# Front feed-forward stage: the aggregate loaded by SyncE, two tiles a turn, in place of seven loads by ScalarE at the start

### Which function is being tuned?

```python
xn = layernorm(x)
agg = segment_sum(xn[src], dst, num_segments=6250)      # 100000 edges, sorted by dst
gnn = relu(xn @ self_w.T + self_b + agg @ neigh_w.T + neigh_b)
a = flow_attention(ln_affine(xn))                        # q, k, v by 512x512 weights, 8 heads
xm = xn + a
h = ln_affine(xm) ; mix = xm + gelu(h @ W1 + b1) @ W2 + b2   # 512 -> 256 -> 512
x = x + gnn + mix
x = x + moe(layernorm(x))                               # 8 experts, the best 2 of each row
```

### Which lines change?

ScalarE no longer issues the seven loads of `agg` at the start of the stage; its first work is the copies of the weights. SyncE issues 24 loads of two tiles and one of a single tile, one load in each of turns 0 to 24, between that turn's load of X and its store of XM. At the end SyncE waits for 25 loads in place of 7.

```diff
-        AGG_LOADS = 7
-        assert TILES % AGG_LOADS == 0
+        AGG_TILES = 2
+        AGG_LOADS = TILES // AGG_TILES
+        assert AGG_LOADS < FRONT and TILES == AGG_TILES * AGG_LOADS + 1
...
-                stages(e, FRONT, (6, load_qs), (4, load_xn), (3, load_x), (0, store))
+                def load_agg(t, s):
+                    if isinstance(t, int) and t > AGG_LOADS:
+                        return
+                    n = 1 if isinstance(t, int) and t == AGG_LOADS else AGG_TILES
+                    e.dma_start(agg[:, bass.ds(AGG_TILES * D * t, n * D)].rearrange("p (t d) -> p t d", d=D),
+                                self_d[bass.ds(AGG_TILES * P * t, n * P), :].rearrange("(t p) d -> p t d", p=P))\
+                        .then_inc(s_agg, 16)
+
+                stages(e, FRONT, (6, load_qs), (4, load_xn), (3, load_x), (0, load_agg), (0, store))
...
-                e.wait_ge(s_agg, 16 * AGG_LOADS)
+                e.wait_ge(s_agg, 16 * (AGG_LOADS + 1))
...
             @block.scalar
             def _(e):
-                for i in range(AGG_LOADS):
-                    n = TILES // AGG_LOADS
-                    e.dma_start(agg[:, i * n * D:(i + 1) * n * D].rearrange("p (t d) -> p t d", d=D),
-                                self_d[i * n * P:(i + 1) * n * P, :].rearrange("(t p) d -> p t d", p=P))\
-                        .then_inc(s_agg, 16)
                 e.wait_ge(s_in4, 16 * 9)
```

### What does the profiler show before the change?

How to read it: one execution, slowest core, us unless ns; L and a number is a source line. 1 busy time by engine, 2 the same in 40 slices (tenths; PEclk the granted TensorE clock), 3 DMA queues, 4 the chain that set the end, 5 groups by cost and what they waited for, 6 DMA issues and landing times. The chain is left out here.

```text
span 3350.8 us, 49802 instructions
## 1 busy us (share of the span) xinstructions
PE 2842.3 (85%) x11444; PEld 1862.5 (56%) x11445; DVE 2230.0 (67%) x3560; ACT 601.4 (18%) x1069; POOL 2284.7 (68%) x2884
## 2 busy tenths in 40 slices
PE   5869999989888939968888988888888686799898
PEld 2438888745467727743433433343343584687687
DVE  9945555476576537857777777777776568566566
ACT  1003333201111113310000000000000343233233
POOL 0077777588888877757777777777777783565565
PEclk7979999999989969989999999999999556899999
DMA  2414444465566454447777767777777673576564
GB/s 101 132 50 154 154 150 153 145 217 198 206 211 215 164 204 132 134 149 217 220 212 218 219 209 218 213 223 212 217 224 181 216 256 100 175 260 230 163 196 145
DMA packets 283792, 619.17 MB, mean 185 GB/s; under 512 B 57671, under 2 KB 62800, under 8 KB 283625
## 3 DMA queue, kind: packets, MB, share of 16 engines
q0 software_dynamic: 120416, 316.67, 31.9%
q1 hardware_dynamic: 135656, 249.51, 21.9%
q10 hardware_dynamic: 27552, 51.39, 4.2%
HBM read 461.65 MB, written 161.39 MB: 186 GB/s over the span
## 5 line engine op out<-in xcount | busy, mean ns | idle before, releaser
L212 POOL DMA_INDIRECT rec_d<-rec,to x782 | 886.8, 1134 | 229.3 <-issue 226.0
L1598 POOL DMA_INDIRECT gathered<-y_d,from x834 | 793.4, 951 | 234.0 <-issue 219.6
L1629 PE MATMUL PA<-gathered,onehot 128*128 128x512 f32 x1668 | 831.2, 632 | 80.2 <-DMA gathered<-y_d,from 67.2
L1721 DVE TENSOR_TENSOR agg<-agg,PA 128x512 f32 x834 | 571.9, 686 | 222.8 <-PE PA L1629 145.8
L1629 PEld LDWEIGHTS PA<-gathered,onehot 128*128 128x128 f32 x1668 | 303.2, 198 | 517.8 <-issue 261.4
L1708 DVE TENSOR_TENSOR onehot<-PC,row_f 128x768 f32<-128x768 f32 x139 | 132.3, 952 | 82.5 <-PE PA L1629 82.5
L2433 DVE TENSOR_TENSOR ZLm<-PTZm,ZHm 128x512 fp32r<-128x512 f32 x112 | 77.4, 691 | 151.2 <-ACT ZHm L2411 151.2
L2366 PE MATMUL PHm<-e_hi,ZHm 128*128 x448 | 137.6, 307 | 4.8 <-DVE ZLm L2433 4.5
L2330 POOL DMA_INDIRECT ZX<-zx_d,from_m x112 | 111.0, 991 | 28.2 <-issue 19.3
L2366 PE MATMUL PHm<-e_hi,ZLm 128*128 x448 | 126.2, 282 | 0.0
L2366 PE MATMUL PHm<-e_lo,ZHm 128*128 x448 | 126.1, 281 | 0.0
(11 more groups left out here) (448 smaller groups left out, 6772.8 us busy)
## 6 DMA issues: line engine op xcount, KB each, us to landing
Qc<-q_d SPq DMA_DIRECT2D x14, 1792.0 KB, 17.1
Kc<-k_d SPq DMA_DIRECT2D x14, 1792.0 KB, 10.5
gathered<-y_d,from POOLq DMA_INDIRECT x834, 3.8
xn_d<-XN SPq DMA_DIRECT2D x49, 256.0 KB
q_d<-Q SPq DMA_DIRECT2D x49, 256.0 KB, 2.0
k_d<-K SPq DMA_DIRECT2D x49, 256.0 KB
v_d<-V SPq DMA_DIRECT2D x49, 256.0 KB, 2.0
XNc<-xn_d ACTq DMA_DIRECT2D x49, 256.0 KB, 5.6
```

What stands on the lines that cost most here:

```text
L212: e.indirect_dma_start(dest, bass.IndirectOffsetOnAxis(to[s][0:rows, j:j + 1], 0), rec[s][0:rows, 2 * j:2 * j + 2], None).then_inc(scat.se ...
L1598: e.indirect_dma_start(gathered[s][j][:, :], None, y_d, bass.IndirectOffsetOnAxis(from8[s][:, j:j + 1], 0))\
L1629: e.matmul(PA[j][:, :], onehot[s][:, j, :], gathered[s][j][:, :], start=True, stop=True)\
L1721: e.tensor_tensor(rows, rows, PA[j][:, :], ALU.add).then_inc(f_add.sem, 1)
```

### How fast was the old version?

| what | value |
|---|---|
| median time | 3356.68 us |
| profiled execution: span | 3350.8 us |
| profiled execution: granted TensorE clock, mean | 0.913 of full speed |
| busy share PE / DVE / ACT / POOL | 85% / 67% / 18% / 68% |
| front stage in the trace | about 1195 to 1460 us |
| loads of `agg` | 7 issues by ScalarE, 1792.0 KB each, landing 20.4 us (median) after issue |
| stores of `xm` | 26 issues by SyncE, 256.0 KB each |

### What was expected?

VectorE in program order was taken to bound the front stage at about 7.9 us a turn. Later store landings, 24 x 0.8 = 19 us, less 2 us at the start, gave 17 us slower: 3374 us, range 3348 to 3390 us.

### Did it help?

Change in run time: +1.1%.

| | before | after |
|---|---|---|
| median time | 3353.43 us (4 runs, 3346.35 to 3356.74) | 3388.03 us (4 runs, 3383.89 to 3393.83) |
| ratio | | 1.0114, 95% interval 1.0101 to 1.0127 |
| profiled execution, span | 3350.8 us | 3392.1 us |
| first to last store of XM, first issue to last | 1265.1 to 1455.8: 190.7 us | 1269.2 to 1501.4: 232.2 us |
| add of the gathered rows in the next stage, first to last | 1474.1 to 2606.2: 1132.1 us | 1519.1 to 2646.3: 1127.2 us |

The change costs 34.6 us in the median. In the profiled pair, the stretch between the first and the last store of the front stage is 41.5 us longer, about the whole difference of the spans (41.3 us); that the stage begins 4.1 us later and the next stage's adds take 4.9 us less nearly cancels. The profiled execution of the kernel after is the slowest of its four (3393.83 us), so the pair shows more than the median does.

What follows compares the result with a forecast made beforehand.

Steps and rivals of the forecast that it cites:

- What bounds the stage: Front stage, steady state: VectorE in program order sets a turn of about 7.9 us; its wait for XM's store ends last.
- The start: Start of the front stage: ScalarE's earlier weight copies win at most 1.95 us plus whatever the scatters gain; taken as 2 us.
- the price of the delay: Steady turns of the front stage: XM's store lands an estimated 0.8 us later, 24 x 0.8 = 19 us.
- The sum: Front stage: 512 KB take 1.6 us at 327 GB/s, 0.8 us remains in each of 24 turns, 19 us.
- the gap ahead of the store: SyncE's queue, between load of X (1304.81) and store (1307.57): hides a part of the 1.6 us, leaving 0.8 us.
- The strongest way to the other side: SyncE's queue drains before the store: turn unchanged, start gives 2 us and up to 8 more, about 3350 us.
- Which queue: Front stage: in each of 24 turns 512 KB enter SyncE's queue between the load of X and the store.

### Why was the prediction right in direction and half in size?

The prediction was 17 us slower, 3374 us; measured were 34.6 us, 3388.03 us.

**The main cause.** The loads of the aggregate stand just ahead of the store of XM. They delay its landing, and VectorE, which sets the turn, waits for that store before it may write the buffer again. In the profiled pair that wait grew from 22.6 to 48.5 us, and the stretch from first to last store from 190.7 to 232.2 us. With the load issued behind the store, and everything else as in the change, the kernel took 3353.01 us, 1.0004 of the time before. With two more XM buffers and the load left where the change put it, the wait vanished although the stores still landed after 4.6 us (median), and the stretch took 177.4 us.

**What bounds the stage: right.** The prediction said that VectorE in program order sets the turn and that the wait for the store ends last. VectorE is busy 6.4 to 6.5 us in each turn looked at, before and after; its longer waits add up to 41.9 us, the stage grew by 41.5 us.

**The start: nearly nothing, as said.** It forecast that the earlier ScalarE wins at most about 2 us, since GpSimd's scatters hold the first root (the inverse square root of the layer norm). ScalarE did start at 1208.05 instead of 1223.08, and VectorE waited 17.03 us for the root. From GpSimd's first scatter work of the stage to the first U it was 53.46 us before (1195.09 to 1248.55) and 52.88 us after (1199.32 to 1252.20): 0.6 us won, not 2. The first U still came 3.65 us later in the trace, because the stage as a whole began 4.2 us later, behind GpSimd's work in the stage before.

**The step that failed: the price of the delay.** The sum took 1.6 us for the 512 KB, let the gap ahead of the store hide half of it, and put an estimate of 0.8 us a turn on VectorE's wait, 19 us in 24 turns. The stretch shows 41.5 us, or 1.7 us for each of its 25 turns, and it came out in two ways that the sum did not have.

First, the gap hides nothing, and the delay isn't even. The sum let the queue drain for the 2.8 us between the load of X and the store, as in one steady turn before the change. In the stage's first turn both kernels issue the store 1.22 us behind the load of X, and what differs in SyncE's queue there is the aggregate's load alone; first the kernel before, then the kernel after:

```profile
1263.88 0.33 SPq L1288 DMA_DIRECT2D Xe<-in_x_dram  x1
1265.10 0.36 SPq L1296 DMA_DIRECT2D xm_d<-XMe  x1
...
1268.67 0.69 DVE L1482 TENSOR_TENSOR XMe<-Xe,Ye 128x512 f32<-128x512 f32 x1 [1.40 <-DMA xm_d<-XMe]
```

```profile
1268.00 0.33 SPq L1289 DMA_DIRECT2D Xe<-in_x_dram  x1
1268.56 0.40 SPq L1303 DMA_DIRECT2D agg<-self_d  x1
1269.22 0.36 SPq L1297 DMA_DIRECT2D xm_d<-XMe  x1
...
1274.69 0.69 DVE L1486 TENSOR_TENSOR XMe<-Xe,Ye 128x512 f32<-128x512 f32 x1 [3.28 <-DMA xm_d<-XMe]
```

VectorE goes on 3.57 us after the store's issue without the aggregate and 5.47 us with it. So the 512 KB cost 1.9 us, near the 1.6 us of the sum, with nothing hidden; and at this distance the row loads ahead of the store hold it as well, 1.5 us beyond the 2.07 us of an undisturbed store. In the change this comes back in every second turn up to about 1460 us: the store stands 0.7 us (1.1 in the last of them) behind the load of the aggregate and 1.2 to 1.6 us behind that of X, and VectorE goes on 5.3 to 6.1 us after the issue. That makes the whole VectorE sequence late while SyncE's loads go out early, so the next store comes 4.4 us behind its load and lands in 2.07 us. Of the 41.5 us this wait is 25.9, about 1.04 a turn.

Second, the wait spreads to TensorE's clock. In the long turn that ends at 1299.93 us TensorE stands 3.41 us waiting for the hidden tile (the output of GELU, which comes from VectorE by way of ScalarE); the attention products behind it take 0.63 us each, where they take 0.39 once the clock is back. The granted clock from 1300 to 1380 us falls from 1.00 to 0.84, its lower level of 1.2 GHz alternating with 2.4. VectorE then waits 11.7 us for those products, where it had not waited at all. From 1300.03 to 1303.44 us they start 0.43 us apart instead of 0.23 in eight steps, which makes them late by an estimate of 1.5 us, more than the 1.14 us that VectorE waits there. The Trainium skill, TensorE: Matmul & The Clock Gate, Part 1, says that the throttled state is the default and activity releases it; this trace agrees, by the 0.63 us behind the 3.41 us of idle. The remaining 4.3 us are more waiting for ScalarE's copy of U, the normalised tile. With the load behind the store the clock in the same stretch is 1.00 again.

The two feed each other, as the rows read: SyncE's loads of a turn stand behind that of q, which may go only when TensorE has transposed the tile in that buffer. In the turn behind the long one that transposition starts at 1305.67 us, behind the slow products, so the aggregate's load goes out at 1308.18, just ahead of the store at 1308.85. No run tried this part by itself.

**The strongest way to the other side** was a queue that has drained before the store arrives, at about 3350 us. It is what happens when the load is put behind the store: 3353.01 us. In the change it holds for every second turn only, until the last few.

**Which queue.** The prediction spoke of SyncE's queue. With the same loads issued by ScalarE, some 2 us ahead of the store, the kernel still took 3378.11 us, 1.0088 of before, and the stores landed after 3.1 us (median), against 2.1 with the load behind the store: the transfers share more than the queue.

### What carries over to other kernels?

A transfer that nobody waits for belongs behind the one that somebody waits for in the same turn, even where the queue looks half empty; another issuing engine was no cure here (1.0088 of the time before, against 1.0114). Before bytes are moved into a loop, look for the store whose landing frees a buffer, and price the delay at the distance that it leaves between the two issues in the worst turn, not at the gap of one undisturbed turn. A wait of a few microseconds in a turn can cost again through TensorE's clock, so a wait that recurs can be worth more than its own length.

### What did the runs show of the hardware that was not expected?

- The granted clock answered to a wait that begins two engines away: a store landing about 3 us late on VectorE's path took the steady clock from 1.00 to 0.84.
- More bytes a second were not slower: with the load behind the store 194 GB/s passed in 80 us at a turn of about 8 us, with four XM buffers 216 GB/s at the shortest turns of all, against 133 GB/s before.
- With four XM buffers the next stage took 1094.3 us instead of 1132.1, with the same operations. TensorE's granted clock there was 0.99 to 1.00 in stretches of 200 us from 1600 to 2400 us, and 0.95 to 0.97 before; whether that is the cause the runs don't say.
- The front stage began when GpSimd was through with its scatters of the stage before: its first work came 4.1 us behind the last of them in all five kernels, at 1195.09 us before, 1199.32 in the change and 1193.63 with four XM buffers. One scatter turn of that earlier stage started at 944.67 us before and 944.98 in the change, a later one at 1059.43 and 1063.94, in code that the change leaves alone. Why they drifted apart was not tried.
